# 7x7 depthwise convolution on TensorE: eight vertical shifts of 16 channels, two output rows for each matmul

**Profile.** One profiled execution on the slowest core, in us unless ns is written; L12 is line 12 of the kernel. 1 busy time (PEld: TensorE's weight loads), 2 busy tenths in 40 slices (PEclk: granted clock), 3 DMA queues, 4 the chain that ended last, 5 costly groups with the idle time before them and its releaser, 6 DMA issues.

```text
span 1215.5 us, 19385 instructions
## 1 busy us (share of the span) xinstructions
PE 1027.9 (85%) x6726; PEld 829.4 (68%) x6727; DVE 504.1 (41%) x784; ACT 303.5 (25%) x745; POOL 339.4 (28%) x416
## 2 busy tenths in 40 slices
PE   7988387789169999999981999999259999999992
PEld 6665276677169999999971632324249999999982
DVE  2936997897800000000006299998910000000004
ACT  3341202202211111111123220000623334443331
POOL 4050198830023333333330500000013333333320
PEclk8979588899679999999995699999669999999995
DMA  3029500005955444554522074473954444554425
GB/s 134 0 52 170 117 2 1 1 1 203 418 219 190 179 173 177 185 191 180 173 84 116 19 166 93 94 201 125 390 191 169 177 173 177 188 190 178 173 100 211
DMA packets 32560, 181.67 MB, mean 149 GB/s; under 512 B 6689, under 2 KB 8865, under 8 KB 19489
## 3 DMA queue, kind: packets, MB, share of 16 engines
q1 hardware_dynamic: 24456, 155.00, 37.9%
q0 software_dynamic: 7920, 25.70, 6.4%
q10 hardware_dynamic: 144, 0.44, 0.1%
HBM read 58.55 MB, written 16.52 MB: 62 GB/s over the span
## 4 chain that ended last, share of the span: by engine, by line
PE 71%; DVE 8%; POOL 8%; DMA 7%; ACT 2%; issue 2%; SPq 0%; DVEq 0%; POOLq 0%; ACTq 0%
PE PS L1426 23%; PE PS L1437 22%; PE PS L1526 10%; DMA arena<-in_ex 4%; POOL shared L476 3%; POOL blocks L479 3%; PE PS L1499 3%; PE PS L1375 2%; DVE tokens L1161 2%; PE PS L1286 1%; PE PS L1417 1%; PE PS L1279 1%; DMA blocks<-th_d,cur_g 1%; PE PS L1309 1%; PE PS L1322 1%
## 5 line engine op out<-in xcount | busy, mean ns | idle before, releaser
L1426 PEld LDWEIGHTS PS<-blocks,tokens 128*128 128x128 f32 x2496 | 295.3, 194 | 9.4 <-issue 4.2
L1426 PE MATMUL PS<-blocks,tokens 128*128 128x128 f32 x2496 | 296.3, 278 | 4.3 <-ACT blocks L703 1.9
L1437 PE MATMUL PS<-arena,blocks 128*128 x1248 | 284.3, 381 | 1.8 <-DVE blocks L1146 0.9
L1437 PEld LDWEIGHTS PS<-arena,blocks 128*128 128x128 f32 x1248 | 232.2, 191 | 31.3 <-issue 2.6
L1375 PE MATMUL PS<-ctab,tokens 128*128 128x128 f32 x800 | 109.4, 293 | 30.5 <-ACT tokens L631 18.7
L1146 DVE TENSOR_TENSOR blocks<-PS,tokens 128x256 f32<-128x256 f32 x39 | 16.6, 425 | 282.3 <-PE PS L1437 282.3
L1144 DVE COPY blocks<-PS 128x256 f32<-128x256 f32 x39 | 16.6, 425 | 280.5 <-PE PS L1437 280.5
L1375 PEld LDWEIGHTS PS<-ctab,tokens 128*128 128x128 f32 x800 | 95.8, 151 | 44.3 <-DVE tokens L929 34.1
L1200 DVE SCALAR_TENSOR_TENSOR arena<-arena,shared 128x899 f32<-128x899 f32 (+8 forms) x96 | 112.6, 1172 | 3.4
L929 DVE TENSOR_TENSOR tokens<-arena,PS 128x1024 f32<-128x1024 f32 x96 | 109.6, 1214 | 9.1 <-ACT PS L625 5.9
L504 POOL DMA_INDIRECT y_d<-blocks,cur_s x78 | 78.3, 1004 | 60.7 <-POOL cur_s L520 59.1
(11 more groups left out here) (239 smaller groups left out, 1039.4 us busy)
## 6 DMA issues: line engine op xcount, KB each, us to landing
tokens<-arena SPq DMA_DIRECT2D x78, 1024.0 KB, 4.6
arena<-in_ex SPq DMA_DIRECT2D x16, 2048.0 KB, 19.6
arena<-arena SPq DMA_DIRECT2D x80, 171.0 KB, 3.8
arena<-y_d SPq DMA_DIRECT2D x16, 512.0 KB, 7.1
arena<-arena SPq DMA_DIRECT2D x8, 600.0 KB, 11.8
th_d<-tokens POOLq DMA_DIRECT2D x2, 2048.0 KB, 15.3
arena<-arena SPq DMA_DIRECT2D x8, 320.0 KB, 9.7
arena<-arena SPq DMA_DIRECT2D x8, 300.0 KB, 9.5
```

Source lines behind the costliest of these rows:

```text
L1426: ins = T.matmul(PS[:, 1 + 2 * buf + j // 4, (j % 4) * P:(j % 4 + 1) * P], w1cur[buf][:, k * HID + j * P:k * HID + (j + 1) * P], xT[:, k], ...
L1437: ins = T.matmul(PS[:, 5, 0:C], hT[buf][:, j], arena[:, bass.ds(e * EW + (KC * HID + j * C), C)], start=(j == 0), stop=(j == KH - 1))
```

**Timings so far.**

- time, three runs (us): 1217.1, 1217.54, 1220.9
- profiled execution: time, span (us): 1218.12, 1215.5
- mean granted TensorE clock: 0.899
- busy share of the span: TensorE, weight load, VectorE, ScalarE, GpSimd: 85%, 68%, 41%, 25%, 28%
- moved by DMA: 181.67 MB, mean 149 GB/s

**Reference program.**

```python
def conv1x1(x, w, b): return einsum('oc,bchw->bohw', w, x) + b
fused = conv1x1(x, w_in, b_in)                 # 256 -> 512 channels
pwa, abc = fused[:, :64], fused[:, 64:]        # 64 and 448 channels
dw_abc = dwconv7(abc, dw_w, dw_b)              # depthwise 7x7, padding 3
dw0, dw1, dw2 = dw_abc[:, :64], dw_abc[:, 64:192], dw_abc[:, 192:]
h = pwa * dw0
h = conv1x1(h, pw0_w, pw0_b) * dw1
h = conv1x1(h, pw1_w, pw1_b) * dw2
return conv1x1(h, w_out, b_out)
# then, for the experts: logits = layernorm(x) @ gate_w, top 2 of 8, gelu MLP
```

**Change tried.**

- TensorE takes units 1 to 6. A stack now holds 8 vertical shifts of 16 channels, and the 32 columns of a weight are 16 channels times 2 output rows, so one matmul gives two output rows of 16 channels from 8 input rows. A step is 64 channels of a unit with all their rows: 7 horizontal taps of 4 column groups, with 512 columns each; for unit 6 only the upper half of the rows, with 256 columns.
- ScalarE writes each unit as two planes, of its even and its odd rows, and stores them in DRAM. The stacks are read from there, 8 transfers for each unit, in place of 16 within SBUF.
- The result of a step goes from PSUM to a staging buffer, and two transfers move it to its place by channel.
- VectorE computes unit 0 and the lower half of unit 6. The last gates are cut in halves, 16 operations in place of 8.
- The gate products leave the turning loop: after the projection, eight matmuls of 512 columns with the gate weights as the stationary side, and four transposes after the second step.
- Expert 3 of the second mixture is loaded once the planes are stored; the seven others after the last gates.

```diff
 EW = KC * HID + KH * C
-DVE_UNITS = (0, 6)
-SPLIT_U, SPLIT_HF = 5, 1
-
 DVE_PARTS = 2
-PE_HALVES = tuple((u, hf) for u in range(1, 6) for hf in range(2))
-PE_UNITS = (1, 2, 3, 4, 5)
-SH, CQ = 4, 32
-NCQ = P // CQ
-STEPS7 = (K7 + SH - 1) // SH
-TAPS_PE = STEPS7 * K7
+PE_UNITS = (1, 2, 3, 4, 5, 6)
+SPLIT_U = 6
+SHIFTS, ROWS2, CC = 8, 2, 16
+NCC = P // CC
+PAIRS = H // ROWS2
 PADC = K7 // 2
 WP = W + 2 * PADC
-SROWS = H + (STEPS7 - 1) * SH
-HP = SROWS + SH - 1
+HP = H + 2 * PADC
+PLANE = HP // 2 * WP
+RUN = PAIRS * WP
+PE_STEPS = tuple((u, b) for u in PE_UNITS for b in range(2))
 FUSED = 512
 HALF = P // 2
 FUSED_PARTS = [(0, HALF), (HALF, HALF), (2 * HALF, P), (2 * HALF + P, P), (2 * HALF + 2 * P, P)]
...
-        STACK, CS = NCQ * SROWS * WP, HP * WP
-        stack = [arena[:, b * STACK:(b + 1) * STACK].rearrange("p (g y x) -> p g y x", g=NCQ, x=WP) for b in range(2)]
-        csrc = arena[:, 2 * STACK:2 * STACK + UNITS * CS].rearrange("p (u y x) -> p u y x", u=UNITS, x=WP)
-        cdst_at = 2 * STACK + UNITS * CS
+        CS, STACK = HP * WP, NCC * RUN
+        planes = arena[:, 2 * STACK:2 * STACK + 6 * CS].rearrange("p (u n) -> p u n", u=6)
+        stack = [arena[:, b * STACK:(b + 1) * STACK].rearrange("p (g y x) -> p g y x", g=NCC, x=WP) for b in range(2)]
+        raster = arena[:, 6 * CS + 2 * STACK:8 * CS + 2 * STACK].rearrange("p (u y x) -> p u y x", u=DVE_PARTS, x=WP)
+        cdst_at = 8 * CS + 2 * STACK
...
+        DG = K7 * ROWS2 * CC
+        xg_rows = ures[:, 3 * CK:4 * CK]
+        lower = ures[:, 2 * CK:3 * CK]
+        stage = [ures[:, i * CK:(i + 1) * CK] for i in range(2)]
...
+        cpad_d = [nc.dram_tensor(f"cpad_d{u}", [P, CS], F32) for u in PE_UNITS]
...
-                for e in range(E) if m == 0 else (3, 2, 0, 1, 4, 5, 6, 7):
-                    if m == 1:
-                        if e == 3:
-                            sp.wait_ge(s_h0, 1)
-                        elif e == 2:
-                            sp.wait_ge(s_cps, len(PE_HALVES) - 2)
-                            sp.wait_ge(s_p0, NCK)
-                        elif e == 0:
-                            sp.wait_ge(s_h2, 2 * NCK)
-                        elif e == E - 1:
-                            sp.wait_ge(s_wo, NT)
+                for e in [e for e in range(E) if m == 0 or e != 3]:
+                    if m == 1 and e == 0:
+                        sp.wait_ge(s_h2, 4 * NCK)
+                    elif m == 1 and e == E - 1:
+                        sp.wait_ge(s_wo, NT)
                     sp.dma_start(arena[:, e * EW:(e + 1) * EW], experts[m][e]).then_inc(s_w, 16)
                 if m == 0:
...
             expert_weights(0)
 
             for i, u in enumerate(PE_UNITS):
-                if i == 0:
-                    sp.wait_ge(s_pad, 4)
-                sp.wait_ge(s_cfo, FUSED_TILES.index((2 + (u - 1) // 2, 1 + 2 * ((u - 1) % 2))) + 1)
+                sp.wait_ge(s_planes[i % 2], 16 * (i // 2 + 1))
                 if i >= 2:
                     sp.wait_ge(s_cps, 2 * (i - 1))
-                for g in range(NCQ):
-                    for sh in range(SH):
-                        sp.dma_start(stack[i % 2][sh * CQ:(sh + 1) * CQ, g], csrc[g * CQ:(g + 1) * CQ, u, sh:sh + SROWS]).then_inc(s_stack[i % 2], 16)
-            sp.wait_ge(s_stack[1], 16 * NCQ * SH * 2)
-            sp.wait_ge(s_stack[0], 16 * NCQ * SH * 3)
+                for sh in range(SHIFTS):
+                    at = sh % 2 * PLANE + sh // 2 * WP
+                    sp.dma_start(stack[i % 2][sh::SHIFTS].rearrange("p g y x -> p g (y x)"),
+                                 cpad_d[i][:, :].rearrange("(g c) n -> c g n", g=NCC)[:, :, at:at + RUN]).then_inc(s_stack[i % 2], 16)
+                if i == 3:
+                    for j in range(2):
+                        sp.wait_ge(s_planes[j], 16 * len(PE_UNITS) // 2)
+                    sp.dma_start(arena[:, 3 * EW:4 * EW], experts[1][3]).then_inc(s_w, 16)
             expert_weights(1)
 
...
                 if o == 1:
                     pool.wait_ge(s_cto, NT // 2)
-                for g in range(NCQ):
-                    nc.gpsimd.tensor_tensor(diag[o][g], const("eye_sh").unsqueeze(1).broadcast_to([P, TAPS_PE, CQ]),
-                                            dsh[:, o, g].unsqueeze(2).broadcast_to([P, TAPS_PE, CQ]), ALU.mult).then_inc(s_dg, 1)
+                flat = blocks[:, 0:NCC * DG] if o == 0 else th[:, (o - 1) * NCC * DG:o * NCC * DG]
+                for hf in range(2):
+                    n = NCC * K7 // 2
+                    nc.gpsimd.tensor_tensor(flat[:, hf * n * 32:(hf + 1) * n * 32].rearrange("p (n c r) -> p n c r", c=CC, r=ROWS2),
+                                            const("eye_c").unsqueeze(1).unsqueeze(3).broadcast_to([P, n, CC, ROWS2]),
+                                            dsh[:, o, hf * n * ROWS2:(hf + 1) * n * ROWS2].rearrange("p (n r) -> p n r", r=ROWS2).unsqueeze(2).broadcast_to([P, n, CC, ROWS2]),
+                                            ALU.mult).then_inc(s_dg, 1)
             nc.gpsimd.tensor_tensor(tok3, tok3, shared[:, WC_N:WC_N + C].unsqueeze(1).broadcast_to([P, NT, C]), ALU.add).then_inc(s_bo, 1)
...
-            act.wait_ge(s_gw, 5)
-            nc.scalar.activation(prep_logits, PS[:, 7, 0:P], ACT.Copy).then_inc(s_gwo, 1)
...
                 y0 = (q % 2) * (H // 2)
+                bias = b_in[:, o:o + 1]
                 if o == 0:
-                    nc.scalar.activation(pwa[:, y0 * W:y0 * W + CK], src, ACT.Identity, bias=b_in[:, o:o + 1]).then_inc(s_cfo, 1)
+                    nc.scalar.activation(pwa[:, y0 * W:y0 * W + CK], src, ACT.Identity, bias=bias).then_inc(s_cfo, 1)
+                elif o == 1:
+                    nc.scalar.activation(raster[:, 0, PADC + y0:PADC + y0 + H // 2, PADC:PADC + W], rows(src), ACT.Identity, bias=bias).then_inc(s_cfo, 1)
                 else:
-                    u = 0 if o == 1 else 2 * o - 3 + q // 2
-                    nc.scalar.activation(csrc[:, u, PADC + y0:PADC + y0 + H // 2, PADC:PADC + W], rows(src), ACT.Identity,
-                                         bias=b_in[:, o:o + 1]).then_inc(s_cfo, 1)
-            for i, (u, hf) in enumerate(PE_HALVES[:-1]):
-                act.wait_ge(s_cps, i + 1)
-                nc.scalar.activation(cdst[:, u, hf * CK:(hf + 1) * CK], PS[:, i % 2, :], ACT.Identity, bias=cpart("dw_b")[:, u:u + 1]).then_inc(s_cpo, 1)
+                    u = 2 * o - 3 + q // 2
+                    pair = planes[:, u - 1].rearrange("p (r y x) -> p r y x", r=2, x=WP)
+                    for odd in range(2):
+                        at = y0 // 2 + 1 + odd
+                        ins = nc.scalar.activation(pair[:, 1 - odd, at:at + H // 4, PADC:PADC + W], src.rearrange("p (y r x) -> p r y x", r=2, x=W)[:, odd],
+                                                   ACT.Identity, bias=bias)
+                    if u == SPLIT_U:
+                        ins = nc.scalar.activation(raster[:, 1, PADC + y0:PADC + y0 + H // 2, PADC:PADC + W], rows(src), ACT.Identity, bias=bias)
+                    ins.then_inc(s_cfo, 1)
+                    if q % 2:
+                        if n == FUSED_TILES.index((2, 1)):
+                            act.wait_ge(s_pad, 12)
+                        act.wait_ge(s_cfo, n + 1)
+                        j = PE_UNITS.index(u)
+                        if j >= 2:
+                            act.wait_ge(s_planes[j % 2], 16 * (j // 2))
+                        act.dma_start(cpad_d[j][:, :], planes[:, j]).then_inc(s_planes[j % 2], 16)
+            act.wait_ge(s_gw, 5)
+            nc.scalar.activation(xg_rows, PS[:, 7, :], ACT.Copy).then_inc(s_gwo, 1)
+            for n, (u, b) in enumerate(PE_STEPS):
+                if n == 3:
+                    act.wait_ge(s_gw, 6)
+                    nc.scalar.activation(prep_logits.rearrange("p (q j e) -> p q j e", q=4, e=E), PS[:, 6, :].rearrange("p (j q m) -> p q j m", j=4, q=4)[:, :, :, 0:E],
+                                         ACT.Copy).then_inc(s_gwo, 1)
+                cols = CK // 2 if u == SPLIT_U else CK
+                if n >= 2:
+                    act.wait_ge(s_cmoved[n % 2], 32 * (n // 2))
+                act.wait_ge(s_cps, n + 1)
+                o = (u - 1) // 2
+                nc.scalar.activation(stage[n % 2][:, 0:cols], PS[:, n % 2, 0:cols], ACT.Identity, bias=cpart("dw_bs")[:, 2 * o + b:2 * o + b + 1]).then_inc(s_cpo, 1)
+                act.wait_ge(s_cpo, n + 1)
+                for odd in range(2):
+                    act.dma_start(cdst[b * HALF:(b + 1) * HALF, u, odd * CK:odd * CK + cols], stage[n % 2][odd::2, 0:cols]).then_inc(s_cmoved[n % 2], 16)
 
             moe(1)
 
...
+            dve.wait_ge(s_cfo, FUSED_TILES.index((1, 1)) + 1)
+            dve.wait_ge(s_pad, 12)
+            iv, ov = raster[:, 0, PADC:PADC + H, PADC:PADC + W], cdst[:, 0].rearrange("p (y x) -> p y x", y=H)
+            for ti, (ky, kx) in enumerate(taps7):
+                w = dwc[:, 0, K7 * ky + kx:K7 * ky + kx + 1]
```

(147 more changed lines are left out.)

33 lines of the change are left out of this document (9 added, 24 removed).

**Predicted.** TensorE was taken to set the stage's end nearly all the way, with VectorE's units hidden beside it. Terms: 6 - 1.7 + 47 - 4 - 4 = 43 us, so 1217.5 - 43 = 1174 us, range 1162 to 1190.

**After the run.** New time over old: 0.9684, so faster.

The changed kernel took 1180.96 us (median of four runs, 1178.88 to 1183.09) against 1219.01 us; ratio 0.9684, 95% interval 0.966 to 0.9707: 38 us less, 3.2%. The profiled execution's span went from 1215.5 to 1177.1 us.

What follows compares the result with a forecast made beforehand.

Steps and rivals of the forecast that it cites:

- the gate products: Turning loop before the first projection: moving them out keeps 6 us of about 12.6, less about 1.7 us for the product elsewhere.
- the stacks: Convolution's input reads through DRAM: 4 us allowed for late arrival and the expert load behind them.
- VectorE: Beside the convolution: becomes a near equal of TensorE, ending near 787 us; 4 us charged, with the wait for h0.
- the end of the stage: After the last convolution products, put near 796 us: the sum held no term for longer work before the output projection.
- The convolution's matmuls: 7x7 convolution on TensorE: 1064 matmul records become 616, 111 us become 64 us, 47 us less.
- the step on the clock: First projection: clock rises near 690 us as before, so starting 12.6 us earlier keeps about half, 6 us.
- The way to end slower: Convolution: strided DRAM reads reach only about 100 GB/s, six stacks take some 25 us each, near 1225 us; slower 0.03.

**Why the prediction came out, and which steps of it did not.**

The forecast was 1174 us (1162 to 1190), faster with a chance of 0.95; the kernel took 1180.96 us. The direction and the main term were right. Four other terms were not (the gate products, the stacks, VectorE and the end of the stage), and that the time came out within 7 us is in part luck, since they cancel.

**The convolution's matmuls: right, and the main cause.** The prediction put them at 111 us before and 64 us after, 47 us less. The chain shows 73.77 + 36.87 + 6.26 = 116.9 us before, and after it five full units at 12.46 us and a half one of 6.33 us, 68.6 us: 48.3 us less. Both absolute numbers were some 5 us low. They took the 96 records of a 10 us window as the rate, but a window also counts the records that reach over its edges (the two halves of that window show 52 each); the chain has 667 records in 73.77 us, 9.0 a us. The difference did not suffer. Eight shifts of 16 channels with two output rows need 7 taps where four shifts of 32 channels needed 14: a unit costs TensorE 12.46 us, where 4.75 units took 116.9 us, or 24.6 each. That is what made the kernel faster. With the whole change except that the gate products were put back in the turning loop, the kernel took 1195.75 us, 0.9808 (0.9778 to 0.9838) of the time before, so most of the gain does not come from them. No run put the old tiling back by itself; its share is read from the chain of waits.

**The gate products: the term was too small, since the step on the clock failed.** The prediction assumed that the clock would rise at the same moment as before, so that the projection, moved 12.6 us ahead, would lose half of that; it counted 6 us, less 1.7 us for the product done elsewhere. In fact the loop went from 18.3 to 4.4 us and the projection kept its length (30.8 and 30.4 us), so 14.3 us were gained up to its end, less 1.90 us for the eight wide products and 0.59 us for four transposes. TensorE was 100% busy through 18.3 us of turns and 8-column products and was granted 0.50 throughout, the 1.2 GHz level; it went to 2.4 GHz 4.2 to 5.7 us after the 512-column matmuls of the projection began, in the kernel before, in the changed one and with the products put back. With the products put back in the loop the kernel took 15 us more; 10.3 us of the 15.9 us by which the stage grew are theirs, the other 5.7 us were longer waits for stacks in that execution.

**The stacks: 4 us allowed, 17 us paid.** The prediction named the risk of late stacks, and set the old rate of 223 GB/s (11.2 us for a stack, against 11.7 us of matmuls) beside it, but counted neither the stores, the result moves and the expert load on the same engines, nor the lower clock behind each wait. The transfers of 304 KB for the stacks made up 14.9 of the 23.67 MB that moved from 685 to 800 us; alone, at 205 GB/s, a stack would take 12.1 us and nearly keep up with the 12.46 us of a unit. TensorE waited 1.54 + 4.02 + 6.76 = 12.3 us, and two units ran partly at the lower clock, 15.24 + 14.18 - 2 x 12.46 = 4.5 us. The DMA engines were full at about 205 GB/s. What held them, as far as the runs separate it, is the set of partitions that a transfer writes: 16 partitions eight apart. With each transfer spread over 64 partitions two apart, the same bytes from the same addresses in runs of the same length, the kernel took 1170.74 us, and the long waits were gone; with every read begun at a multiple of 256 bytes instead, it took 1181.79 us and the waits and the rate stayed. Half the bytes at the old partitions also took the waits for stacks away (1175.45 us). The spread transfers were also half as large and twice as many. Their size is not the cause: over the time that their packets took, transfers of the same 152 KB to the old partitions, with half of every stack, moved 205 and 211 GB/s, the spread ones 262 and 270. Their number was not tried by itself. Not all of the 16.8 us can be had back by faster stacks: the spread transfers gave 10 us, since TensorE then waits for VectorE.

The Trainium skill's page "SBUF — State Buffer", section "Door 1: The DMA port swizzle", gives the port of a partition from bits 2 to 4 and bit 6 of its number. Sixteen partitions eight apart then share one value of bit 2, so they reach 8 of the 16 ports, for which the page states about 218 GB/s as the limit of large transfers, and 64 partitions two apart reach all 16. The measured 205 GB/s and the gain from the wider spread agree with it. The 262 and 270 GB/s of the spread transfers are still far below the 428 GB/s of the expert loads in the kernel before, and no run here shows what held them then.

**VectorE: 4 us charged, none paid.** It finished unit 0 at 745.4 us, and TensorE, late by its waits for the stacks, asked at 750.7 us. The wait was there, but hidden: where the stacks came in time, with the spread transfers and with half of every stack, it stood at 3.70 and 3.51 us, and the eight products behind it took 3.11 and 3.79 us instead of 1.92.

**The end: 4 us that the sum did not hold.** The last step's result now passes through ScalarE, a transfer of 2.06 us and seven gates before the output projection may begin, 804.17 - 797.60 = 6.6 us after the last convolution matmul. Before, 839.81 to 842.57 us, it was 2.8 us. (The prediction's 842.53 us is the end of the last gate there; the last product ended at 841.74.)

The terms add up: 14.3 - 2.5 + 48.3 - 16.8 - 3.8 = 39.5 us, against 39.8 us measured in the stage. In the sum of the prediction they stood as 6 - 1.7 + 47 - 8 = 43 us. The stacks and the end cost 12.8 + 3.8 = 16.6 us more than it held; the gate products gave 7.5 us more, VectorE's 4 us were not paid and the matmuls gave 1.3 us more, 12.8 us together, so the miss was small.

**The way to end slower did not come.** The prediction gave 1225 us if the reads from DRAM reached only 100 GB/s; they ran at 205. Its figures were also not of one piece: six stacks of 25 us against 11.7 us of matmuls each are some 80 us of waits, and 1225 us leaves room for about 50.

**What stays open.** Why the wait before unit 3 is there without any expert load (4.71 us with the load moved away) was not taken apart further than to bytes. With the products put back in the loop the waits for stacks were 5.7 us longer, for which no run gives a reason. The clock rose ahead of the projection in two executions, with the products out of the loop, for which no run gives a reason.

**What to carry to other kernels.**

Count the columns that a matmul streams for each useful output before anything else: packing two output rows into the weight's columns halved TensorE's taps. Then ask of every buffer that feeds it how fast the transfers run in this kernel with all their neighbours, and which partitions each one writes; a full DMA share at half the rate seen elsewhere can point to the destination, and waits of 4.0 and 6.8 us cost another 2.8 and 1.7 us at the lower clock. Small matmuls ahead of large ones cost twice here, by their own time and by a clock that was still down when the wide ones began.

**What the runs showed of the hardware.**

- A DMA share of 1.05 does not tell the rate: 205 GB/s with stacks written to 16 partitions eight apart, and 428 GB/s in the kernel before, at a share of 1.01, while it loaded experts of 2 MB over 128 partitions. The same stacks written to 64 partitions two apart moved 262 and 270 GB/s over the time that their packets took.
- The granted clock stood at 0.50 through 18.3 us in which TensorE was 100% busy with matmuls of 8 and 128 columns, before the change and with the products put back, and rose 4.2 to 5.7 us after the 512-column matmuls began. In two executions without the 8-column products it rose before they began.
- After idle times of 4.02 and 6.76 us the next 12.46 us of matmuls took 15.24 and 14.18 us; after 1.16 and 1.54 us they took their usual time. After 2.86 us, with the gate products put back, they took 14.07 us.
- Work moved off a full DMA queue came back: the 2 MB of an expert moved to the end made the first expert matmul 3.0 us later.
